# Attention statistics spread over five steps, residual loaded in place, and a stacked last chunk of gate and up

**Profile.** One profiled execution on the slowest core, in us unless ns is written; L12 is line 12 of the kernel. 1 busy time (PEld: TensorE's weight loads), 2 busy tenths in 40 slices (PEclk: granted clock), 3 DMA queues, 4 the chain that ended last, 5 costly groups with the idle time before them and its releaser, 6 DMA issues.

```text
span 1389.4 us, 30555 instructions
## 1 busy us (share of the span) xinstructions
PE 1287.2 (93%) x10052; PEld 1226.4 (88%) x10052; DVE 1068.2 (77%) x2558; ACT 788.3 (57%) x2574; POOL 420.1 (30%) x325
## 2 busy tenths in 40 slices
PE   5999999999999999999799978889999988999997
PEld 5989999999999999999689978888888877999997
DVE  5778878798888879788655659999999974666665
ACT  4555555555555555555534459888999972333333
POOL 3433416051332506143244430333221233111211
PEclk9999999999999999999999989999999998999999
DMA  6410101000000100002232154534434400001001
GB/s 229 152 56 2 36 0 34 0 15 19 15 19 0 35 0 15 19 15 80 84 91 68 56 157 130 152 115 145 121 113 113 144 16 23 24 24 44 23 23 38
DMA packets 49324, 84.99 MB, mean 61 GB/s; under 512 B 4832, under 2 KB 23824, under 8 KB 49232
## 3 DMA queue, kind: packets, MB, share of 16 engines
q1 hardware_dynamic: 43648, 62.41, 15.0%
q0 software_dynamic: 5488, 22.01, 5.1%
q10 hardware_dynamic: 144, 0.02, 0.0%
HBM read 56.89 MB, written 30.15 MB: 63 GB/s over the span
## 4 chain that ended last, share of the span: by engine, by line
PE 53%; DVE 19%; ACT 12%; issue 9%; DMA 2%; POOL 2%; SPq 1%; DVEq 0%; ACTq 0%; POOLq 0%
PE bank L1375 45%; ACT pt_f L803 3%; ACT work L803 3%; PE bank L1473 3%; DVE nmax L1182 3%; ACT bank L725 2%; DVE work L1054 1%; DVE nmax L1029 1%; ACT raw L812 1%; DVE h L960 1%; DVE pt L1064 1%; DMA stack_rows<-qk 1%; DMA v<-stack_rows 1%; ACT h_f L685 1%; PE bank L1389 1%
## 5 line engine op out<-in xcount | busy, mean ns | idle before, releaser
L1375 PE MATMUL bank<-h,W 128*128 128x256 f32 x3336 | 463.5, 289 | 19.1 <-DVE h L960 16.3
L1375 PEld LDWEIGHTS bank<-h,W 128*128 128x128 f32 x3336 | 423.0, 194 | 23.5 <-issue 18.2
L521 POOL TENSOR_TENSOR raw<-raw 128x660 f32<-128x660 f32 x105 | 173.7, 1654 | 278.0 <-DVE raw L1047 274.2
L720 ACT ACTIVATE ot<-bank 128x256 fp32r<-128x256 f32 x128 | 49.3, 385 | 202.3 <-PE bank L1375 202.3
L1182 DVE TENSOR_REDUCE nmax<-bank 128x2 f32<-128x256 f32 (+1 forms) x256 | 129.4, 548 | 10.8 <-PE bank L1575 10.8
L725 ACT ACTIVATE bank<-bank,nmax 128x256 f32<-128x256 f32 x256 | 114.2, 446 | 35.6 <-DVE nmax L1029 35.0
L476 POOL TENSOR_TENSOR rstd<-ve,mhalf 128x2 f32<-128x2 f32 x33 | 23.7, 717 | 350.4 <-DVE ve L936 350.4
L1375 PE MATMUL bank<-qk 128*128 128x256 f32 x768 | 114.9, 285 | 14.2 <-DVE work L1054 14.1
L1375 PE MATMUL bank<-pt,W 128*128 128x256 f32 x816 | 119.8, 285 | 2.2 <-DVE pt L1310 1.6
L1375 PE MATMUL bank<-W,h 128*128 128x512 f32 (+1 forms) x468 | 120.9, 379 | 0.6 <-DVE W L986 0.6
L803 ACT ACTIVATE work<-bank,nmax 128x128 f32<-128x128 f32 (+1 forms) x256 | 106.8, 464 | 20.3 <-DVE nmax L1182 20.1
(11 more groups left out here) (184 smaller groups left out, 2789.4 us busy)
## 6 DMA issues: line engine op xcount, KB each, us to landing
stack_rows<-qk SPq DMA_DIRECT2D x64, 256.0 KB, 3.0
W<-stack_rows SPq DMA_DIRECT2D x16, 512.0 KB, 4.2
spare<-x_steps POOLq DMA_DIRECT2D x25, 256.0 KB, 3.1
raw<-wqkv SPq DMA_DIRECT2D x12, 512.0 KB, 4.9
x_steps<-xn SPq DMA_DIRECT2D x24, 256.0 KB, 2.1
x_cur<-x_steps SPq DMA_DIRECT2D x24, 256.0 KB, 2.8
v<-stack_rows SPq DMA_DIRECT2D x32, 128.0 KB, 4.4
W<-stack_rows SPq DMA_DIRECT2D x32, 128.0 KB, 4.5
```

The lines of the kernel that those rows point to most:

```text
L521: nc.gpsimd.tensor_tensor(decoded, decoded, entries(j), ALU.add).then_inc(pchain, 1)
L720: nc.scalar.activation(ot[:, n % 4, 0, :], bank[4][:, 0:T], ACT.Copy).then_inc(o_hi, 1)
L1375: ins = nc.tensor.matmul(ps, w(j, wp), m(j, mp), start=(first and j == 0 and a == 0), stop=(last and j == n - 1 and a == 2), **kw)
```

**Starting point.**

| | before |
|---|---|
| median of three runs | 1392.92 us (1391.98 to 1394.82) |
| profiled execution | 1390.95 us, span 1389.4 us |
| TensorE matmul busy | 1287.2 us (93%) |
| VectorE busy | 1068.2 us (77%) |
| ScalarE busy | 788.3 us (57%) |
| GpSimd busy | 420.1 us (30%) |

**Computes.**

```python
h = _layernorm(x) * (1 + ca) + sa
x = x + ga * _L0_attn_ref(h, w_qkv, w_out)          # 16 heads of 128
h = _layernorm(x) * (1 + cb) + sb
x = x + gb * _L0_ffn_ref(h, lut, gate_idx, up_idx, down_idx)
...                                                  # layer 1: differential attention, 8 experts

def _L0_ffn_ref(x, lut, gate_idx, up_idx, down_idx):  # INTER = 688 units, HIDDEN = 256
    gate = einsum('bsh,oh->bso', x, lut[gate_idx])
    up = einsum('bsh,oh->bso', x, lut[up_idx])
    return einsum('bsh,oh->bso', silu(gate) * up, lut[down_idx])
```

**Modification.** In the first attention, the batch's input is loaded straight into `x_cur` before the residual is added, and the input of the batch after it into `x_next`, as a load of its own; the copy from one to the other is gone. The row of modulation and the first statistics stand in step 9, the second in step 10, their aggregate in step 11, and the two halves of the normalization in steps 12 and 13. The modulation table of the first batch is made in four parts. In the feed-forward, the gate columns of the last 48 units and, from column 64 on, their up columns form one chunk of 128, made by one group of six matmuls; SiLU and the operations on its result work on 48 partitions. The up weights have five chunks, so the flat weights shrink from 4608 to 4352 values per partition, and each decoded part from 660 to 624.

```diff
+LAST = INTER - (FK - 1) * P
+UP_AT = 64
-FLAT_B = 2 * CC * FP + FK * C
+FLAT_B = CC * FP + CC * (FP - P) + FK * C
...
+        def valid(k):
+            return slice(0, LAST if k == FK - 1 else P)
+        def up_ps(k):
+            return bank[k % 4][UP_AT:UP_AT + LAST, 0:T] if k == FK - 1 else bank[k % 4][:, T:2 * T]
...
-            def exchange(s, dst, place=x_cur, ahead_by=1):
+            def exchange(s, dst, ahead=False):
                 sp.wait_ge(x_moved, at(x_moved, s))
                 sp.sem_inc(sp_carrier, 1)
                 sp.dma_start(dst, x_out[:, :, :]).then_inc(x_store, 16)
-                sp.dma_start(place[:, :, :], x_steps[s + ahead_by]).then_inc(x_load, 16)
+                sp.dma_start(x_cur[:, :, :], x_steps[s + 1]).then_inc(x_load, 16)
+                if ahead:
+                    sp.dma_start(x_next[:, :, :], x_steps[s + 2]).then_inc(x_ahead, 16)
...
-            def table():
+            def table(part):
...
             def finish(s, late=False):
                 dve.wait_ge(yt_full, at(yt_full, s))
+                dve.wait_ge(x_load, at(x_load, s - 1, 15))
+                dve.sem_inc(carrier, 1)
                 if late:
-                    dve.wait_ge(x_load, at(x_load, s - 1, 15))
-                    dve.sem_inc(carrier, 1)
                     dve.wait_ge(x_store, at(x_store, s - 1, 15))
                     dve.sem_inc(carrier, 1)
-                add = nc.vector.tensor_tensor(x_out[:, :, :], x_cur[:, :, :],
-                                              tr_ps[:, :].rearrange("p (t n) -> p t n", t=TT), ALU.add)
-                if late:
-                    add.then_inc(x_moved, 1)
-                else:
-                    add.then_inc(dcom2, 1)
-                    dve.wait_ge(dcom2, at(dcom2, s))
-                    nc.vector.tensor_copy(x_cur[:, :, :], x_next[:, :, :]).then_inc(x_moved, 1)
+                nc.vector.tensor_tensor(x_out[:, :, :], x_cur[:, :, :],
+                                        tr_ps[:, :].rearrange("p (t n) -> p t n", t=TT), ALU.add).then_inc(x_moved, 1)
...
-                if cur and i == 12:
+                if cur and i == 9:
                     if prev:
-                        dve.wait_ge(x_load, at(x_load, b - 1, 15))
+                        dve.wait_ge(x_ahead, at(x_ahead, b - 1, 15))
+                        dve.sem_inc(carrier, 1)
                     else:
                         dve.wait_ge(x_second, 16)
-                    prep_stats(b + 1, x_next)
-                if cur and i == 13:
-                    prep_apply(b + 1, x_next)
+                    modulation(b + 1)
+                    moments_of(b + 1, x_next, 0)
+                if cur and i == 10:
+                    moments_of(b + 1, x_next, 1)
+                if cur and i == 11:
+                    moments_end(b + 1)
+                if cur and i in (12, 13):
+                    apply_to(b + 1, x_next, xn, i - 12)
...
-                if i == 10:
-                    table()
+                if i in (10, 11, 12, 14):
+                    table((10, 11, 12, 14).index(i))
...
-                    nc.vector.tensor_tensor(guf[:, k % 2, :], sg[:, k % 2, :], bank[k % 4][:, T:2 * T], ALU.mult
+                    nc.vector.tensor_tensor(guf[valid(k), k % 2, :], sg[valid(k), k % 2, :], up_ps(k), ALU.mult
                                             ).then_inc(gu_mul, 1)
...
-                    for x, w in enumerate((WG, WU)):
+                    for x, w in enumerate((WG, WU)[:2 if k < FK - 1 else 1]):
                         last = three(bank[k % 4][:, x * T:(x + 1) * T],
                                      lambda j, a: w[:, a, j, k * P:(k + 1) * P], lambda j, a: h[:, a, j, :], CC)
```

More of the change, by code:

```diff
@@ L159, in program @@
         WG = WB[:, :, 0:CC * FP].rearrange("p l (c n) -> p l c n", c=CC)
-        WU = WB[:, :, CC * FP:2 * CC * FP].rearrange("p l (c n) -> p l c n", c=CC)
-        WD = WB[:, :, 2 * CC * FP:FLAT_B].rearrange("p l (k n) -> p l k n", k=FK)
+        WU = WB[:, :, CC * FP:CC * (2 * FP - P)].rearrange("p l (c n) -> p l c n", c=CC)
+        WD = WB[:, :, CC * (2 * FP - P):FLAT_B].rearrange("p l (k n) -> p l k n", k=FK)
         C0 = 2 * FLAT_B
@@ L235, in program @@
         x_load = sem("x_load", 16, 16)
+        x_ahead = sem("x_ahead", 16)
         x_store = sem("x_store", 16, 16)
@@ L254, in program @@
         sp_carrier = sem("sp_carrier")
-        dcom2 = sem("dcom2")
         dcom = sem("dcom")
@@ L427, in stack @@
                                  q_rows[half, 32 * i:32 * i + 32]).then_inc(stack_in[half], 16)
-            with sp.Fori(0, B) as s:
-                exchange(s, x_steps[s + B], x_next, 2)
+            with sp.Fori(0, B - 1) as s:
+                exchange(s, x_steps[s + B], ahead=True)
                 stored(s)
-            with sp.Fori(B, 2 * B - 2) as s:
+            with sp.Fori(B - 1, 2 * B - 2) as s:
                 exchange(s, x_steps[s + B])
@@ L776, in chunk @@
                     act.wait_ge(gu_mul, at(gu_mul, b, k - 2))
-                    nc.scalar.activation(sg[:, k % 2, :], bank[k % 4][:, 0:T], ACT.Silu).then_inc(gu_silu, 1)
+                    nc.scalar.activation(sg[valid(k), k % 2, :], bank[k % 4][valid(k), 0:T], ACT.Silu).then_inc(gu_silu, 1)
                 n = k - 1
@@ L781, in chunk @@
                     act.wait_ge(down_done, at(down_done, b, last_user(n % FK, 4, FK) - (n < 0) * FK))
-                    nc.scalar.activation(gu_slot(n % FK, 0), guf[:, n % 2, :], ACT.Copy).then_inc(gu_hi, 1)
+                    rows = valid(n % FK)
+                    nc.scalar.activation(gu_slot(n % FK, 0)[rows], guf[rows, n % 2, :], ACT.Copy).then_inc(gu_hi, 1)
             for k in range(FK):
@@ L892, in shifts @@
                 link(nc.vector.tensor_scalar(mod[:, 0:B, 2:4], mod[:, 0:B, 2:4], 1.0, None, ALU.add))
-            def table():
[L896 to L901, removed]
+            def table(part):
                 scale = mod[:, B:STEPS, 2:4]
-                link(nc.vector.tensor_scalar(scale, scale, 1.0, None, ALU.add))
                 gt = work[:, 1024:1024 + 2 * STEPS].rearrange("p (s k) -> p s k", k=2)
                 ga = mod[:, 0:STEPS, 4:6]
[L906 to L910, removed]
+                if part == 0:
+                    dve.wait_ge(mod_ps, len(mods))
+                    src = tr_ps[:, 0:192].rearrange("p (l k b) -> p l b k", l=2, k=12)
+                    nc.vector.tensor_copy(mod[:, 0:B, 4:6], src[:, 0, :, 4:6])
+                    nc.vector.tensor_copy(mod[:, B:2 * B, :], src[:, 0, :, 6:12])
+                    nc.vector.tensor_copy(mod[:, 2 * B:3 * B, :], src[:, 1, :, 0:6])
+                    link(nc.vector.tensor_copy(mod[:, 3 * B:4 * B, :], src[:, 1, :, 6:12]))
+                if part == 1:
+                    link(nc.vector.tensor_scalar(scale, scale, 1.0, None, ALU.add))
+                    link(nc.vector.tensor_scalar(gt, ga, 0.0, 2.0, ALU.is_ge, ALU.mult))
+                if part == 2:
+                    link(nc.vector.tensor_scalar(gt, gt, -1.0, None, ALU.add))
+                    link(nc.vector.tensor_tensor(ga, ga, gt, ALU.mult))
+                if part == 3:
+                    link(nc.vector.tensor_scalar(ga, ga, 0.25, None, ALU.max))
+                    link(nc.vector.tensor_tensor(ga, ga, gt, ALU.mult))
             def modulation(s):
@@ L920, in moments, with moments_of, moments_end @@
             def moments(s, x):
-                n = [0]
-                def step_link(ins):
-                    n[0] += 1
+                for t in range(TT):
+                    moments_of(s, x, t)
+                moments_end(s)
+            def moments_of(s, x, t):
+                ins = nc.vector.bn_stats(stats[:, t, :], x[:, t, :])
+                if t == TT - 1:
                     ins.then_inc(dcom, 1)
[L927 to L931, removed]
+            def moments_end(s):
+                dve.wait_ge(dcom, s * 2 + 1)
                 dve.sem_inc(carrier, 1)
@@ L934, in moments, with apply_to @@
                     last = nc.vector.bn_aggr(mv[:, t, :], stats[:, t, :])
-                step_link(last)
+                last.then_inc(dcom, 1)
+                dve.wait_ge(dcom, s * 2 + 2)
                 nc.vector.tensor_scalar(ve[:, :], mv[:, :, 1], EPS, None, ALU.add).then_inc(var_ok, 1)
             def prep_apply(s, x, xn=xn):
-                if xn is x_out:
-                    dve.wait_ge(x_store, at(x_store, s - 2, 15))
-                    dve.sem_inc(carrier, 1)
-                dve.wait_ge(rstd_ok, at(rstd_ok, s))
                 for t in range(TT):
-                    last = nc.vector.tensor_scalar(xn[:, t, :], x[:, t, :], mv[:, t, 0:1], rstd[:, t:t + 1],
-                                                   ALU.subtract, ALU.mult)
-                last.then_inc(xn_ok, 1)
+                    apply_to(s, x, xn, t)
+            def apply_to(s, x, xn, t):
+                if t == 0:
+                    if xn is x_out:
```

(17 more changed lines are left out.)

**After the run.** The kernel now needs 1.0% less time.

The changed kernel takes 1378.54 us (median of four runs, 1377.57 to 1380.79), the kernel before 1393.05 us (1391.98 to 1394.82): a ratio of 0.9897, 95% interval 0.988 to 0.9914. The profiled execution took 1378.22 us, its span is 1376.5 us, 12.9 us less than before.

The account below looks back on a forecast made before the run. The prediction took TensorE to bound the kernel in both the first attention and the feed-forward; 8 us plus 5.8 us made 13.8 us off 1392.9, so 1379.5 us with a little lost, range 1375 to 1386.

Parts of the forecast that it names:

- The term of the attention: First attention: dropping the copy and cutting the statistics removes three TensorE waits, about 1.15 us in each of seven batches, 8 us.
- The shorter decoding: Decoding of the weights, 5% shorter: off the path or worth a fraction of a microsecond.
- The modulation table in four parts: First batch of the first attention only: off the path or worth a fraction of a microsecond.
- The step that failed: Feed-forward, last chunk: six fewer matmuls move operand write and TensorE's next batch 0.72 us earlier, eight batches, 5.8 us.
- The counter-case of the prediction: First attention: spread pieces stall in VectorE's decoding steps, two new TensorE waits of 1 us per batch, 14 us, ending at 1393 us.

Follow-up runs that it names:

- the feed-forward half alone: The kernel before with the stacked last chunk, shorter flat weights and decoding of 624 columns, copy and statistics as before: 1390.79 us, ratio 0.9988.

**Why the prediction came out right in sum and wrong in one of its terms.**

The forecast was 1379.5 us, 8 us from the first attention and 5.8 us from the feed-forward. The kernel took 1378.54 us for 1393.05: in the profiles the attention gave 11.8 us in its last seven batches and the feed-forward none. That the sum held is luck: one term was too small and the other did not exist.

- **The main cause** is the copy of the next input, taken out of VectorE's order in the first attention. It took 1.43 us while one of GpSimd's additions ran beside it, and 0.45 us in the one batch where none did. With the copy out, each of seven batches takes 1.00 us less (79.49 to 78.49): 7.0 us. With nothing removed, but the residual's addition and the copy moved by five steps, to where GpSimd is idle, the copy took 0.43 us and the kernel 1384.93 us for 1392.93. That place is also free of VectorE's decoding, so this run does not tell the shorter copy from the better place; but with the decoding shorter and the copy in its old place, the copy took 1.27 us, and TensorE's wait behind it was 0.52 us for 0.76.
- **The term of the attention** (waits of 0.76 and 0.24 us behind the copy and 0.15 us behind the statistics, about 1.15 us in each of seven batches) named the right waits and undersized them. Waiting as the profile brackets it, from a group's modelled end to the next start, fell by 8.1 us in the seven batches, but their time by 11.77 (79.80 to 78.12 us each). Groups of matmuls that follow each other 0.72 us apart are given 0.88 us each, so a bracket leaves out about 0.16 us of every wait: around the two waits, four groups' starts span 2.38 us for 3.62, which is 1.24 us for 1.00 in brackets. The spread statistics are worth 0.37 us a batch (78.49 to 78.12), where the bracket had shown 0.15.
- **The shorter decoding** was put at a fraction of a microsecond, which was too low: with the feed-forward half alone a batch falls from 79.80 to 79.49 us, 2.2 us in seven. Once the copy is out and the statistics are spread it is 0.14 us a batch.
- **The modulation table in four parts** was put off the path or at a fraction of a microsecond as well, and what it is worth stays open. The first batch, where it stands, took 88.88 to 91.26 us in four kernels with the table in one go and 87.38 to 89.30 in three with four parts; TensorE's longest wait in it was 2.1 to 2.2 us or 3.7 to 3.8 with either. Two of the kernels run the same code in it and took 89.08 and 91.26 us.
- **The step that failed** is that in the feed-forward the writing of the operand and TensorE's next batch "move earlier by the full 0.72 us: eight batches, 5.8 us". The six matmuls went and their group ended earlier, but TensorE's batches in the feed-forward stayed 15.3 us long. The prediction took the 0.58 us of VectorE's cast of the operand as its own length. It is 0.43 us alone; the rest was already waiting for GpSimd's subtraction for the next layer's weights, which ended 0.29 us before the cast did. Started 0.72 us earlier, the cast ran beside all that was left of the subtraction, took 1.27 us, and again ended 0.29 us behind it, so TensorE's wait grew from 0.87 to 1.25 us. The next batch stood 3.16 us behind the start of the last chunk, for 3.19. With the feed-forward half alone, six batches took 91.98 us for 92.12. With GpSimd's splitting of those weights made to wait for the operand the cast took 0.43 us, the wait was 0.64 us and a steady batch 14.48 us: what had held the time was GpSimd, and no order within VectorE.
- The counter-case of the prediction, new waits in the steps that decode, did not come: TensorE's waits in the seven batches fell to 3.2 us, none of them behind the new places of the statistics.

**What to carry to other kernels.**

Before a saving of TensorE is counted, look at what the next engine's instruction runs beside. A copy or cast of VectorE that lasts longer in one place than in another (0.43 us here, 1.27 or 1.43 beside a subtraction or addition of GpSimd) may end with its neighbour, and then an earlier input does not make it end earlier. Moving it can pay like removing it: the same copy five steps later, in a step with more room, gave 8 us. And size a wait by the distance from start to start of the groups around it, against the same groups undisturbed, not by its bracket.

**What was not expected of the hardware.**

- VectorE's 128x512 copies and casts from SBUF to SBUF ended with GpSimd's addition or subtraction beside them: 0.27 to 0.28 us behind it for the copy in the kernel before, 0.28 to 0.29 us for the cast before and after, whether the cast began 0.36 or 1.06 us into the subtraction. Even the copy of 128x2 values, 0.16 us as a rule, took 1.26 us once in the kernel before beside such a subtraction. Not every copy did: the 128x48 copies out of PSUM took 0.20 us each in the middle of one.
- VectorE's subtractions with an input in PSUM kept their 0.68 us beside GpSimd's additions. The Trainium skill, "SBUF — State Buffer", section "Who interferes with whom", puts two SBUF inputs in conflict with GpSimd's reads; that agrees with VectorE's low half of the gate product, both inputs in SBUF, which took 0.64 us beside GpSimd's cast and 0.42 us where GpSimd waited.
